# Scores of blocks 2 to 7 from rounded halves of k and masked q, in three passes in place of one fp32 matmul

## The diff under test

In blocks 2 to 7 the score comes from three passes on rounded halves. The masked q is written by ScalarE as its rounded part, and a new piece "ZL" on VectorE subtracts that part from q, in four operations of 32x128 for each score. A new piece "KS", once for each chunk, rounds the chunk of k on ScalarE (128x512) and subtracts on VectorE (128x512); its two buffers stand where earlier buffers of the opening were. Once, before block 2, ScalarE fills the four new buffers of masked q with zeros. Space is found by laying the logits and some small router tiles over others. Blocks 0 and 1 keep the fp32 matmul. The places of all pieces in PLACES and SECOND and the starts in TIMES are other numbers than before, and ZL and KS get places there; of the tables only the rows of Z, S, ZL and KS are shown.

```diff
--- before.py
+++ after.py
@@ -75,41 +75,43 @@
 PLACES = {
...
-    "Z": (14.15, 15.97, 20.41, 22.38, 23.01, 24.61, 26.44, 26.78, 29.75, 30.64, 32.03, 34.5, 40.7, 41.39, 43.66, 43.86,),
+    "Z": (14.05, 14.32, 18.72, 21.67, 22.34, 22.37, 25.07, 25.67, 29.75, 30.35, 34.1, 34.54, 39.14, 42.72, 43.32, 43.38,),
...
-    "S": (17.08, 20.04, 22.02, 22.74, 27.06, 27.43, 28.36, 30.29, 33.59, 34.32, 36.44, 37.73, 43.36, 43.97, 45.59, 46,),
+    "S": (16.71, 19.76, 21.93, 22.21, 24.75, 27.31, 29.12, 30, 33.9, 34.41, 37.18, 37.52, 43.17, 43.9, 45.89, 46.69,),
...
+    "ZL": (15.36, 16.13, 20.78, 22.06, 22.63, 23.62, 25.12, 28.43, 30.54, 30.55, 34.31, 34.65, 39.67, 43.54, 43.61, 43.96,),
+    "KS": (16.55, 21.5, 24.24, 39.93,),
 }
...
 }
 TIMES = {
-    "start": (-1.11, 42.07, 76.13, 121.02, 164.63, 208.24, 251.89, 295.46,),
-    "fill": (47.31,),
+    "start": (-1.12, 42.54, 76.26, 120.66, 164.48, 208.31, 252.58, 296.18,),
+    "fill": (49.45,),
 }
-ARGS = {"Z": (NC, G), "S": (NC, G)}
+SPLIT_FROM = 2
+ARGS = {"Z": (NC, G), "ZL": (NC, G), "S": (NC, G)}
 
 
 WARM = {}
@@ -200,7 +203,7 @@
             places = OPENING.get(kind, places)
         elif a == 1:
             places = SECOND.get(kind, places)
-        if a == 0 and kind == "xto":
+        if a == 0 and kind == "xto" or a < SPLIT_FROM and kind in ("ZL", "KS"):
             continue
         shape = ARGS.get(kind, (len(places),) if len(places) > 1 else ())
         for args, at in zip(itertools.product(*(range(n) for n in shape)), places):
@@ -422,7 +425,7 @@
 
 PIECES = schedule()
 
-PARTS = {"N1A": "V", "N1B": "V", "N1": "A", "W": "AV", "T1": "PAV", "QK": "PA", "V": "PV", "KT": "PV", "Z": "A", "QD": "V", "S": "PV",
+PARTS = {"N1A": "V", "N1B": "V", "N1": "A", "W": "AV", "T1": "PAV", "QK": "PA", "V": "PV", "KT": "PV", "Z": "A", "ZL": "V", "KS": "AV", "QD": "V", "S": "PV",
          "IP": "PAV", "ST": "PV", "OUT": "PV", "LO": "V", "LN": "A", "L": "V", "LX": "A", "T2": "PAV", "R1": "PA", "R2": "PV",
          "SM1": "AV", "SM2": "V", "SM3": "V", "SM4": "V", "CM": "V", "RK": "PV", "PG": "V", "SP": "V",
          "SPL": "AV", "GA": "P", "UP": "P", "SI": "AV", "HH": "A", "HL": "V", "DN": "P", "EV": "A",
@@ -502,6 +505,10 @@
 
         xt_hi = sb("xT_hi", [KT, TOK], F32R)
         xt_lo = sb("xT_lo", [KT, TOK], F32R)
+        key_parts = ExitStack()
+        kc_hi = sb("k_chunk_hi", [2, G, P], F32R, scope=key_parts)
+        kc_lo = sb("k_chunk_lo", [2, G, P], F32R, scope=key_parts)
+        key_parts.close()
         raw = sb("ffn_w_raw", [RAW, UNIT])
         shs = sb("shared_staged", [2, D])
 
@@ -553,33 +560,36 @@
         qT = sb("qT", [G, TOK], scope=phase1)
         kT = sb("kT", [G, TOK], scope=phase1)
         v = sb("v", [NC, D], scope=phase1)
-        qz = sb("q_one_head", [2, GH, P], scope=phase1)
+        first_scores = ExitStack()
+        qz = sb("q_one_head", [2, GH, P], scope=first_scores)
+        first_scores.close()
+        qz_hi = sb("q_one_head_hi", [2, GH, P], F32R, scope=phase1)
+        qz_lo = sb("q_one_head_lo", [2, GH, P], F32R, scope=phase1)
         kd = sb("k_decayed", [D], scope=phase1)
         probs = sb("probsT", [G, GH, P], scope=phase1)
         state = sb("state", [G, P], scope=phase1)
         heads_state = sb("state_by_head", [G, HD], scope=phase1)
-        rows = sb("logits_T", [TOK], scope=phase1)
         oT_hi = sb("attT_hi", [G, P], F32R, scope=phase1)
         oT_lo = sb("attT_lo", [G, P], F32R, scope=phase1)
         o = sb("projected", [2, D], scope=phase1)
         x1 = sb("x1", [2, D], scope=phase1)
-        lgT = rows
+        lgT = o[:, 1, :]
         lg = sb("logits", [NC, R], scope=phase1)
         sm = {n: sb("router_" + n, [NC, w], scope=phase1) for n, w in [
             ("max", 1), ("d", E), ("e", E), ("z", 1), ("sum", 1), ("rcp", 1), ("p", E), ("m1", 1), ("m2", 1),
             ("oh", E), ("key", E), ("km", 1), ("s", 1), ("rs", 1)]}
         chosen = sb("chosen", [NC, E], scope=phase1)
         before = sb("chosen_before", [NC + 1, E], scope=phase1)
-        posE = sb("pos_by_expert", [NC, E], scope=phase1)
-        posT = sb("pos_masked", [2, NC, E], scope=phase1)
         cnt, pages, new, cum, page_end, page_base, away, fresh, had, had_end = (sb(n, [E], scope=phase1) for n in (
             "count", "pages", "pages_new", "pages_cum", "page_end", "page_base", "page_away", "page_fresh", "pages_had",
             "pages_had_end"))
         total = sb("pages_total", [1], scope=phase1)
         owner, owner_new, later = (sb(n, [NG], scope=phase1) for n in ("page_owner", "page_owner_new", "page_later"))
-        above = sb("count_above", [E, 16], scope=phase1)
-        upto_new = sb("pages_new_upto", [E, E], scope=phase1)
         past = sb("page_past", [NG, E], scope=phase1)
+        above = past[:, 0:16, :].rearrange("p g e -> p (g e)").rearrange("p (e n) -> p e n", n=16)
+        upto_new = past[:, 16:24, :]
+        posT = past[:, 24:32, :].rearrange("p (k c) e -> p k c e", c=NC)
+        posE = past[:, 32:36, :]
         rw_raw = xn2[:, 1, 0:RWW].rearrange("p (k r) -> p k r", r=R)
         unused_row = [xn2[:, 2 + i, :] for i in range(SUB)]
         raw_flat = raw[:, :, :].rearrange("p r u -> p (r u)")
@@ -647,7 +657,7 @@
         const_in, late_in = sem("const_in"), sem("late_const_in")
         const_v, const_a, const_p = sem("const_v"), sem("const_a"), sem("const_p")
         p_piece, a_piece, v_piece = sem("pe_piece"), sem("act_piece"), sem("dve_piece")
-        v_step = sem("dve_step")
+        v_step, halves_zero = sem("dve_step"), sem("one_head_halves_zero")
         x_in = [sem(f"x_in{i}") for i in range(NC)]
         xr_in = [sem(f"x_residual_in{i}") for i in range(2)]
         wr_in = [sem(f"att_w_raw_in{i}") for i in range(WAR)]
@@ -962,8 +972,13 @@
                 pe.wait_ge(a_piece, done("A", "Z", a, c, g))
                 if c == 0:
                     pe.wait_ge(a_piece, done("A", "QK", a, G + g))
-                mm = pe.matmul(b, qk_of(a)[1][:, g, c * P:(c + 1) * P], qz[:, g % 2].rearrange("p h t -> p (h t)"),
-                               start=True, stop=True)
+                if a < SPLIT_FROM:
+                    mm = pe.matmul(b, qk_of(a)[1][:, g, c * P:(c + 1) * P], qz[:, g % 2].rearrange("p h t -> p (h t)"),
+                                   start=True, stop=True)
+                else:
+                    pe.wait_ge(v_piece, max(done("V", "KS", a, c), done("V", "ZL", a, c, g)))
+                    mm = three(pe, b, kc_hi[:, c % 2, g, :], kc_lo[:, c % 2, g, :], qz_hi[:, g % 2].rearrange("p h t -> p (h t)"),
+                               qz_lo[:, g % 2].rearrange("p h t -> p (h t)"), True, True)
             elif kind == "IP":
                 c, = args
                 pe.wait_ge(v_piece, max(done("V", "S", a, c, G - 1), done("V", "V", a, c), done("V", "KT", a, c),
@@ -1170,9 +1185,25 @@
                 n = (a * NC + c) * G + g
                 if n >= 2:
                     act.wait_ge(p_piece, done("P", "S", (n - 2) // (NC * G), *divmod((n - 2) % (NC * G), G)))
+                if (a, c, g) == (SPLIT_FROM, 0, 0):
+                    act.wait_ge(p_piece, done("P", "S", a - 1, NC - 1, G - 1))
+                    for i in range(2):
+                        for part in (qz_hi, qz_lo):
+                            act.activation(part[:, i, :, :], ones[:, :].unsqueeze(1).to_broadcast([P, GH, P]), ACT.Copy, scale=0.0
+                                           ).then_inc(halves_zero, 1)
+                    act.wait_ge(halves_zero, 4)
                 for j in range(GH):
                     r = slice(j * HD, (j + 1) * HD)
-                    op = act.copy(qz[r, g % 2, j, :], qk_of(a)[0][r, g, c * P:(c + 1) * P])
+                    op = act.copy((qz if a < SPLIT_FROM else qz_hi)[r, g % 2, j, :], qk_of(a)[0][r, g, c * P:(c + 1) * P])
+            elif kind == "KS":
+                c, = args
+                if c == 0:
+                    act.wait_ge(a_piece, done("A", "QK", a, 2 * G - 1))
+                if (a, c) == (SPLIT_FROM, 0):
+                    act.wait_ge(v_piece, max(done("V", "SPL", n, half) for n in range(NT) for half in range(2)))
+                if NC * a + c >= NC * SPLIT_FROM + 2:
+                    act.wait_ge(p_piece, done("P", "S", *divmod(NC * a + c - 2, NC), G - 1))
+                op = act.copy(kc_hi[:, c % 2, :, :], kT[:, :, c * P:(c + 1) * P])
             elif kind == "IP":
                 c, = args
                 if c or a:
@@ -1463,9 +1494,23 @@
                     if a % (SEQ // TOK) == 0:
                         ve.memset(state[:, :, :], 0.0)
                 op = ve.tensor_tensor(kd[:, :], b, dk[:, :], ALU.mult)
+            elif kind == "KS":
+                c, = args
+                ve.wait_ge(a_piece, done("A", "KS", a, c))
+                op = ve.tensor_tensor(kc_lo[:, c % 2, :, :], kT[:, :, c * P:(c + 1) * P], kc_hi[:, c % 2, :, :].bitcast(F32),
+                                      ALU.subtract)
+            elif kind == "ZL":
```

(85 more changed lines are left out.)

## The computation

```python
def reference(x, ...):            # x: 4 x 1024 x 512, fp32
    x = x + layernorm(attention(layernorm(x)))
    x = x + layernorm(ffn(layernorm(x)))
    return x

def step(S, inp):                 # attention: 16 heads of 32, chunks of 128 tokens
    qb, kb, vb = inp
    inter = einsum('bhcd,bhde->bhce', qb * decay_q, S)
    scores = einsum('bhcd,bhed->bhce', qb, kb) * dmask
    intra = einsum('bhce,bhed->bhcd', scores, vb)
    S_new = lam_c * S + einsum('bhcd,bhce->bhde', kb * decay_k, vb)
    return S_new, inter + intra

def ffn(x):                       # 8 experts (352 wide), top 2, and a shared FFN (1408 wide)
    combine = normalized top-2 of softmax(x @ router_weight.T)
    out = sum over e of (silu(x @ gate[e].T) * (x @ up[e].T)) @ down[e].T * combine[:, e]
    return out + sigmoid(x @ shared_gate_w.T) * ((silu(x @ sh_gate_w.T) * (x @ sh_up_w.T)) @ sh_down_w.T)
```

## The kernel as it stood

| | before |
|---|---|
| median time, three runs | 1901.29 us |
| profiled execution, its time / its span | 1905.82 us / 1904.0 us |
| TensorE matmul busy | 1838.8 us (97%) |
| TensorE weight load busy | 1509.7 us (79%) |
| VectorE busy | 1063.9 us (56%) |
| ScalarE busy | 843.0 us (44%) |
| GpSimd busy | 438.1 us (23%) |
| mean granted TensorE clock | 0.991 |

### One profiled run, no edit

One profiled execution on the slowest core, in us unless ns is written; L12 is line 12 of the kernel. 1 busy time (PEld: TensorE's weight loads), 2 busy tenths in 40 slices (PEclk: granted clock), 3 DMA queues, 4 the chain that ended last, 5 costly groups with the idle time before them and its releaser, 6 DMA issues. The chain is left out here.

```text
span 1904.0 us, 28903 instructions
## 1 busy us (share of the span) xinstructions
PE 1838.8 (97%) x10616; PEld 1509.7 (79%) x10616; DVE 1063.9 (56%) x2586; ACT 843.0 (44%) x1688; POOL 438.1 (23%) x437
## 2 busy tenths in 40 slices
PE   6999999999999999999999999899999999999996
PEld 4767777777777777787777778788999999999875
DVE  4376753464564563563563544524676666766475
ACT  5345433234244244333333232124666666666453
POOL 1300102000100101101101001121565556655222
PEclk9999989999999999999999999999999999999998
DMA  7988668437647457446655466787798899988597
GB/s 272 319 298 317 233 233 309 155 134 254 244 160 266 172 204 277 178 170 245 233 188 203 172 226 241 262 327 255 217 273 250 265 279 269 271 262 260 120 275 177
DMA packets 137387, 450.58 MB, mean 237 GB/s; under 512 B 16800, under 2 KB 16944, under 8 KB 120480
## 3 DMA queue, kind: packets, MB, share of 16 engines
q1 hardware_dynamic: 87264, 245.41, 37.1%
q0 software_dynamic: 49552, 203.26, 34.5%
q10 hardware_dynamic: 432, 0.07, 0.0%
HBM read 326.63 MB, written 122.04 MB: 236 GB/s over the span
## 5 line engine op out<-in xcount | busy, mean ns | idle before, releaser
L884 PE MATMUL banks<-xT_hi,ffn_gate_up_hi_lo 128*128 128x512 f32 x704 | 295.7, 420 | 7.7 <-DVE hidden_late L1613 4.0
L886 PE MATMUL banks<-xT_hi,ffn_gate_up_hi_lo 128*128 128x512 f32 x704 | 276.2, 392 | 0.0
L885 PE MATMUL banks<-xT_lo,ffn_gate_up_hi_lo 128*128 128x512 f32 x704 | 275.9, 392 | 0.0
L1175 ACT COPY q_one_head<-qT 32x128 f32<-32x128 f32 x448 | 132.3, 295 | 152.1 <-PE banks L965 147.3
L884 PE MATMUL banks<-moe_gu_hi,moe_xT_hi 128*128 128x352 f32 x568 | 189.4, 333 | 0.0
L886 PE MATMUL banks<-moe_gu_hi,moe_xT_lo 128*128 128x352 f32 x568 | 183.3, 323 | 0.0
L885 PE MATMUL banks<-moe_gu_lo,moe_xT_hi 128*128 128x352 f32 x568 | 182.6, 322 | 0.0
L884 PEld LDWEIGHTS banks<-xT_hi,ffn_gate_up_hi_lo 128*128 128x128 f32 x704 | 132.9, 189 | 46.1 <-issue 8.1
L885 PEld LDWEIGHTS banks<-xT_lo,ffn_gate_up_hi_lo 128*128 128x128 f32 x704 | 133.1, 189 | 33.5 <-issue 8.4
L768 POOL DMA_INDIRECT ffn_out<-moe_y,moe_x x71 | 122.4, 1723 | 149.3 <-ACT moe_gu_hi L1239 55.2
L886 PEld LDWEIGHTS banks<-xT_hi,ffn_gate_up_hi_lo 128*128 128x128 f32 x704 | 132.8, 189 | 28.9
(11 more groups left out here) (359 smaller groups left out, 4063.5 us busy)
## 6 DMA issues: line engine op xcount, KB each, us to landing
ffn_gate_up_hi_lo<-ffn_gate_up_split SPq DMA_DIRECT2D x66, 1024.0 KB, 5.0
ffn_down_hi_lo<-ffn_down_split SPq DMA_DIRECT2D x66, 512.0 KB, 4.4
att_w_hi<-att_w_split SPq DMA_DIRECT2D x100, 256.0 KB, 3.6
att_w_lo<-att_w_split SPq DMA_DIRECT2D x100, 256.0 KB, 4.5
x_normed_by_expert<-x_normed POOLq DMA_DIRECT2D x26, 771.0 KB, 18.6
ffn_w_raw<-w_ffn SPq DMA_DIRECT2D x44, 384.0 KB, 6.4
ffn_gate_up_split<-ffn_gate_up_hi_lo SPq DMA_DIRECT2D x11, 1024.0 KB, 4.5
x_in<-x SPq DMA_DIRECT2D x32, 256.0 KB, 5.3
```

The lines of the kernel that those rows point to most:

```text
L884: pe.matmul(out_ap, l_hi, r_hi, start=start, stop=False)
L885: pe.matmul(out_ap, l_hi, r_lo, start=False, stop=False)
L886: return pe.matmul(out_ap, l_lo, r_hi, start=False, stop=stop)
L1175: op = act.copy(qz[r, g % 2, j, :], qk_of(a)[0][r, g, c * P:(c + 1) * P])
```

## Measured

The edit cost 1.5% of the run time.

The changed kernel took 1933.92 us (median of four runs) against 1902.24 us before in the same session. By these medians it is 31.7 us slower. The measured ratio is 1.0148 times the time before, 95% interval 1.0132 to 1.0164, which is some 28 us; the two profiled executions differ by as much (spans of 1932.0 and 1904.0 us). A gain of 14 us had been forecast.

A forecast was written before the change was run, and what follows sets the result against it. TensorE was taken to bound blocks 2 to 7, busy 843 of 855 us. Saving 16 us on scores, less 2 us for waits, gave 1887 us against 1902.24 before, 80% between 1880 and 1896.

The forecast's parts named there:

- The saving, 16 us over 96 scores: TensorE, blocks 2 to 7: three rounded passes at 0.69 us replace an fp32 score at 0.86, 0.17 us less per score.
- The added work on VectorE, 100 to 124 us: Blocks 2 to 7: four 32x128 subtractions per score, 84 to 108 us, and 24 of 128x512, 16 us.
- Off the path as a sum: Blocks 2 to 7: VectorE, rising from 436 to about 545 of 855 us, would not bound; 2 us taken back for waits.
- The strongest way to the other side: Rival: a quarter of the scores make TensorE wait out four subtractions, 26 us against 16 saved, 1911 us; slower given 0.06.
- The places of all pieces are new, a few us either way: Whole order of work: moving all pieces to new places was worth a few us, faster or slower.

## Review

### Why the prediction was wrong

The main cause: TensorE, busy almost without a pause before, now waits for the rounding of q and k, above all for VectorE's subtractions, and the saving is smaller than those waits and the half clock behind them. In blocks 2 to 7 its idle time rose from 6.9 to 28.5 us and 27.3 us ran at a granted clock of 0.50, where none had; with the new order kept but the rounding pieces and the three passes left out, idle time was 2.7 us and the kernel took 1.0005 times the time before. From that kernel to the changed one, 25.2 us of waits at two scores of each block, 2.8 us more of other idle time and 13.7 us lost at half clock, less 16 us saved, add up to 26 us; their ratios, 1.0005 and 1.0148, are 27 us apart.

- **The saving, 16 us over 96 scores: right.** Passes of one score start at 344.13, 344.36 and 344.59, so 0.69 us a score against 0.86 in fp32. TensorE's busy time agrees: with the same order and the halves computed but unread it was 793.4 us in these blocks and in the changed kernel 790.4, 13.7 us of which are the loss at half clock, so its matmuls took 16.7 us less. The Trainium skill, page "FP8 and Floating Point Precision", section "TensorE Precision Notes", says that true fp32 takes four passes through the array; 0.86 us, nearly four times the 0.23 us of a rounded pass, agrees.
- **The added work on VectorE, 100 to 124 us: right, at its upper end**, 124.7 us measured (282 ns for a 32x128 subtraction, 686 ns for a 128x512 one). The Trainium skill, page "VectorE: DVE Perf Modes", section "The TRN2 errata — SBUF-src ops pay a fixed extra latency per instruction", gives an fp32 add of two tensors as (N + 151)/0.96 ns, measured at N = 512 (691 ns) and 2048; at N = 128 that is an estimate of 291 ns. The subtractions of this trace agree within 3%. A quarter of the columns takes 0.41 of the time, so four small subtractions cost 1.16 us where the same columns in one operation took 0.69.
- **"Off the path as a sum", with 2 us given back for waits: this step failed.** The forecast share of VectorE in these blocks, 64%, came true (65%), and was taken for an engine with room. A mean share says nothing of who stands ahead of whom at the scores. The waits came to 25.2 us, not 2, from two causes.
  - *The queue.* With all halves computed in place but read by nobody, and the score still in fp32, the kernel took 1.0074 (1.0058 to 1.0091), 0.7% or 13 us above the run without them. VectorE works in order, and eight subtractions of the next chunk (2.45 us) stood ahead of taking v out of PSUM in block 6, for one; TensorE waited for v 1.8 to 1.9 us once in each block. In the changed kernel the waits for v are 1.0 us in all, since TensorE has already stood at the fourth score when it comes to v, so this cost and the next can't be added up wait by wait.
  - *The dependence.* With the scores reading the halves, each block has two waits at fixed spots: 2.24 us at its first score, which now needs the last projection of k rounded and subtracted where it had needed only the first group of k, and 1.95 us at its fourth, whose subtractions stand behind the taking out of the third. That is 25.2 us in twelve waits. With these subtractions set ahead of the third's way out the second wait went, and the kernel took 1.0069 in place of 1.0148.
- **The half clock was not in the sum at all.** Eight of the twelve waits were followed by 3.4 us at a granted clock of 0.50, the 1.2 GHz level, with passes 0.43 us apart; 13.7 us lost. The Trainium skill, page "TensorE: Matmul & The Clock Gate", section "HAM oscillation — how this bites in real kernels", describes a kernel whose repeated waits for data, some 3 to 5 us each, throw the clock back to half every time; this trace shows the same kind of loss with shorter waits of 1.95 to 2.25 us, and behind eight of twelve.
- **The strongest way to the other side** was named as a quarter of the scores waiting out their subtractions, 26 us, which would give 1911 us, and any slower time was given a chance of 0.06. Twelve of 96 scores waited, six for the halves of q and six for those of k, at 2.1 us each, 25.2 us: that this is nearly its price is luck, since fewer and longer waits make it up. The half clock and 2.8 us of other idle time came on top, which gives some 1927 us; the rest up to the measured 1934 (1930 by the ratio) is not accounted for.
- **"The places of all pieces are new, a few us either way": right.** The new order of the other pieces, with the fp32 score, took 1.0005 (0.9995 to 1.0014). The old order with the rounding pieces set right behind the masked q took 1.0548: the new places, with those of the rounding pieces among them, had cut the loss, not caused it.

The two spots can be mended in part. Moving the first score behind a third of an FFN step, and the fourth score's subtraction ahead of the third's way out, gave 1.0044 (1.0027 to 1.006), 1.0% less than the changed kernel: both waits went, and smaller ones at the transposition of k and at v came. Whether an order exists that keeps the saving is open.

### What to carry to other kernels

Before pricing work that moves from a full engine to one with idle time, list for the first items of each block what now stands between producer and consumer on every queue, and what the new work stands ahead of; the mean busy share answers neither. A wait on an engine that ran without pause costs its length and then, perhaps, a stretch at half clock behind it. To tell queue from dependence, run the new work with nobody reading it; and hold the order of everything else fixed while doing so, since a count that enters the schedule can move the whole merge: the fp32 score in the new order took 1.0251 with the rounding pieces left out before the merging with the FFN, and 1.0005 with them taken out after it.

### What the runs showed of the hardware

That waits so short cost clock was not expected. In the changed kernel eight of the twelve waits of 1.95 to 2.25 us were followed by some 3.4 us at a granted clock of 0.50, four were not; with the halves computed but unread, none of the six waits of 1.8 to 1.9 us was. The length alone does not decide: with only the waits at the fourth score removed, the six of 2.24 us at the first score stayed, and three of them were followed by half clock where five had been, one of the three in block 4, which had escaped before. What decides between them was not tried.
